# Middle attention: transposes of the probabilities one frame behind the scores, weighing two frames behind, in place of two and three

## The chip, the cores and the metric

The kernel runs as one program on one core of a Trainium2 chip. The metric is the device time of an execution in microseconds; the time of a kernel is the median of its runs.

## What is computed

The reference takes x of 8 batches x 256 tokens x 128 features through three residual blocks, each on the layer-normalised x: half of a feed-forward block, an attention block, and half of the same feed-forward block again.

```python
x = x + 0.5 * _L0_ffn_ref(_layernorm(x, axis=-1), ...)
x = x + _L0_attn_ref(_layernorm(x, axis=-1), ...)
x = x + 0.5 * _L0_ffn_ref(_layernorm(x, axis=-1), ...)
```

`_L0_ffn_ref` holds an attention of its own (16 heads of 64, rotary, a window of 128, a sink) and a mixture of 32 experts of which each token takes 4. `_L0_attn_ref`, the middle attention, is the one that the change touches:

```python
scores = jnp.einsum('bhqd,bhkd->bhqk', qs, ks_full).astype(jnp.float32) * sem_scale + jnp.einsum('bhqd,bhkd->bhqk', qg, kg_full).astype(jnp.float32) * geo_scale
scores = jnp.where(mask[None, None], scores, NEG)
probs = jax.nn.softmax(scores, axis=-1).astype(v.dtype)
out = jnp.einsum('bhqk,bhkd->bhqd', probs, v_full)
out = out.transpose(0, 2, 1, 3).reshape(b, t, H * v_hd)
return out @ wo
```

There are 16 heads, with 4 semantic, 4 rotary and 8 value dimensions each; the mask is causal, and each head has one more key, the null key, that every query sees.

## The kernel before

The program goes through five stages: attention of the first layer, its experts, the middle attention, attention of the last layer (its first frames mixed with the last of the middle attention), its experts. `walk` writes that order out once for every engine, and each engine's queue is filled by a function of its own that follows it, so each engine has a fixed order of instructions and waits on semaphores.

**Units and frames.** An attention is cut into units: a round takes two batches, a batch two tiles of 128 queries, a tile four groups of four heads, so a batch has eight units. Units of an even tile see 128 keys, units of an odd tile 256. A frame is one turn of the loop: `Layer.frame` makes its plan, and the functions `run` of the engines fill the queues from it. In frame s, counted in units:

- PE computes the scores of unit s (`mid_scores`, L888 adds the mask, L893 multiplies query and keys) into one of two pairs of banks in turn. Unit s may overwrite its pair when unit s-2 is through the exponential.
- DVE takes the row maxima of unit s (`row_max`, L1191), ACT the exponentials with their sums (`exps`, L1503, four activations, `exp_done` behind the last).
- PE transposes the probabilities of unit s - lag (`turn_probs`, L909): four transposes into one bank for an even tile, eight into two banks for an odd one. They wait for `exp_done` of that unit. DVE copies the first bank to `pT` (`copy_pT`, L1196), ACT the second (`copy_pT1`, L1519).
- PE weighs the values with the probabilities of unit s - lag - 1 (`weigh`, L937), with the `pT` of either engine. The four units of a tile add into one bank, that of the result; after the fourth, ACT copies it to `yraw` (`copy_y`, L1535) and so frees it.

`Layer.lag` is 1 in the attention of the first and last layer and 2 in the middle one. `run` of ACT places `copy_pT1` before the exponentials of the frame where the lag is above 1, and after them where it is 1:

```python
                    if copies and L.lag > 1:
                        k, s = frame.unit(L.lag)
                        copy_pT1(k, s)
                    if frame.unit(0):
                        k, s = frame.unit(0)
                        exps(k, s)
                    for kk, lt in at_slot(frame, (4, 8, 12, 16)):
                        sink_exp(kk, lt)
                    if copies and L.lag == 1:
                        k, s = frame.unit(L.lag)
                        copy_pT1(k, s)
```

**Steps.** Around this pipeline each frame has steps at fixed slots, the lag set aside: for the next batch, in frames 4 to 7 of a batch, the transposed input (`turn_x`, L788, ACT's copy L1496), two rope products (L798, read by DVE at L1163, added up by POOL), two value products (L803, copied by DVE at L1176), two null products (L806); for each tile the spreading of the inverse sums (`spread`, L825, read by DVE at L1240 and L1243) and the projection (`project`, L832, added to x by DVE at L1251). The first step of a frame stands ahead of the scores or between their two halves, the others at its end. In frame 1 of a batch DVE also forms the normaliser (L1216 to L1222), adds the gathered answers of the experts (`combine`, L1293) and takes the statistics (L1094); in frame 2 it normalises (L1118), for which POOL takes a root (L1680). POOL gathers the answers (L1738) and spreads the keys by head (L1666).

**Side banks.** Four banks of PSUM serve all steps, transposes and results. `Board.take` gives each use the bank that its own clock has free first, by the assumed times in `HOLD_US` and `FRAME_US`, and notes the semaphore by which the user before it frees the bank; PE waits for this ahead of the first matmul of the use. So whenever a use stands at another place in the order, all banks after it can be given out in another way, those of the last layer's attention too.

Of the kernel before, what the change touches and what calls it, by code (L numbers as in the profile page):

```python
# [163 lines left out]
class Signals:  # L164
# [3 lines left out]
    def __init__(self, sems, past):  # L168
        self.sems, self.past = sems, past
# [82 lines left out]
class Layer:  # L252
# [5 lines left out]
    def __init__(self, ffn, signals, board, begin):  # L258
        self.ffn, self.signals, self.board, self.begin = ffn, signals, board, begin
        self.ropes = 1 + G if ffn else 2  # L260
        self.width = DH if ffn else VD
        self.values = KV * DH if ffn else P


        self.lag = lag = 1 if ffn else 2

        rope = [("rope", i) for i in range(self.ropes)]
        value = [("value", 0), ("value", 1)]
        self.front = [("turn_x", 0)] + (rope + value if ffn else
                                        rope + value + [("null", 0), ("null", 1)])  # L270

        at = [-1, 0, 1, 2, 3, 4, 5, 6] if ffn else [4, 5, 5, 6, 6, 7, 7]
        self.halves = 2 if ffn else 1
        self.slots = UNITS + (15 if ffn else 5)
        steps = [[] for _ in range(self.slots)]

        for lt in range(4):
            for half in range(self.halves):
                steps[4 * lt + (6 if ffn else 7)].append((0, "spread", self.halves * lt + half))
            steps[4 * lt + 8].append((0, "project", lt))  # L280
            if ffn:
                steps[4 * lt + 10].append((0, "turn_h", lt))
                steps[4 * lt + 11].append((0, "gate", lt))
        fronts = {}
        for b in range(1, BATCH):
            k = (b - 1) // 2
            for step, slot in zip(self.front, at):
                fronts.setdefault(8 * (b - 1) + slot, []).append((k, (b - 2 * k,) + step))


        self.fronts, self.steps = fronts, steps
        self.plan, self.side = [], []
        self.turned, self.result = {}, {}
        self.ahead = [step for k, (b, *step) in fronts.pop(-1, [])]
# [1570 lines left out]
```

How the kernel before makes its waits and increments, by code:

```python
        @block.sync  # L648
# [28 lines left out]
            load(mk[:, :], masks, loaded_second)  # L677
            load(stream[:, 4:TILES, :], tokens[:, 4:TILES, :], loaded_third)
            load(tb[:, T_MID:T_ID], table[:, T_MID:T_ID], loaded_third)
            for half in range(2):
                for kind in range(2):
                    load(wm[:, 0:M_V].rearrange("p (m b c) -> p b m c", m=4, b=4)[:, 2 * half + kind, :, :],
                         mid_w[:, 0:M_V].rearrange("p (m b c) -> p b m c", m=4, b=4)[:, 2 * kind + half, :, :], loaded_third)
            for side in range(2):
                load(wm[:, M_V:M_O].rearrange("p (g s c) -> p s g c", g=G, s=2)[:, side, :, :],
                     mid_w[:, M_V:M_O].rearrange("p (s g c) -> p s g c", s=2, g=G)[:, side, :, :], loaded_third)
            sp.wait_ge(permuted, 128)
            load(wm[:, M_O:M_END], by_half, loaded_third)
            load(null_v[:, :], null_by_half, loaded_third)
# [4 lines left out]
                def swap_pairs(b, i):  # L695
                    r = L.ropes * b + i
                    sp.wait_ge(*S.at("sine_ready", r + 1))
                    for n in range(2):
                        sp.dma_start(swapped[n:P:2, r % RING, :], rot_b[1 - n:P:2, r % RING, :])\
                            .then_inc(S[f"swapped{r % RING}"], 16)
# [26 lines left out]
            def experts(number):  # L728
                S = moe[number]
                L = layers[2 * number]
                sp.wait_ge(pads_zero, 16)
                sp.wait_ge(*S.at("plan_step", 4))
                def row_offsets(g):
```

## Time and profile before

| | |
|---|---|
| median of 3 runs | 1206.99 us (1205.78 to 1208.49) |
| profiled execution, its own time | 1207.14 us |
| its span, first to last instruction | 1205.2 us |
| mean granted clock of TensorE | 0.936 |
| busy PE / DVE / ACT / POOL | 985.2 / 826.1 / 558.7 / 546.2 us |
| matmuls, weight loads on PE | 7868 each |
| middle attention, first scores to last weighing | 494 to 718 us |

Busy times are sums over all stages; each stage has its own limit, so the stage is to be read by itself. The time of a matmul row in a timeline runs from its start to a modelled end, and the next may start before that; the distance of two starts says how long a piece holds PE. The number in brackets behind a row is the time that the engine stood idle before it, with the instruction that ended it. Times of a timeline count from the start of the span. All the rows below that lie between 535 and 562 us belong to two batches in the middle of the stage, which repeats every 26 us.

### The profile page before, as it was taken

To read this page: it belongs to the slowest core of one execution; us is meant where nothing else is said; L and a number is where in the kernel's file an instruction comes from. 1 tells how busy PE (TensorE), PEld (TensorE's weight loads), DVE (VectorE), ACT (ScalarE), POOL (GpSimd) and SP (SyncE) were. 2 spreads that over 40 slices of the span, in tenths; PEclk is the share of its full clock that TensorE was granted. 3 is DMA by queue.
4 is the path that set the end of the run, shared out by engine and by line. 5 is a ranking of instruction groups with operands and counts; after the bars stand their busy time and mean duration, and the time that the engine had idled before them with its cause. 6 is when DMAs were issued, how large, how long until landed. Compare 5 with 4: busy or idle time off the path is not lost.

```text
span 1205.2 us, 25061 instructions
## 1 busy us (share of the span) xinstructions
PE 985.2 (82%) x7868; PEld 710.6 (59%) x7868; DVE 826.1 (69%) x2032; ACT 558.7 (46%) x2140; POOL 546.2 (45%) x715
## 2 busy tenths in 40 slices
PE   2699999999866994799999989999999988387750
PEld 1466676666545884455555556676666765276640
DVE  4678898889543654588788878898889865143334
ACT  0256555555632331366666545655655565132210
POOL 0324564555542002655443232364555544367772
PEclk9699999999987998799999989999999999699985
DMA  8212232211003553100000011232221100133315
GB/s 238 88 51 81 85 112 87 67 41 52 28 19 81 143 150 89 31 21 24 24 19 13 19 44 45 82 112 85 89 75 50 58 20 24 54 93 95 96 48 174
DMA packets 98733, 84.60 MB, mean 70 GB/s; under 512 B 18408, under 2 KB 81525, under 8 KB 98608
## 3 DMA queue, kind: packets, MB, share of 16 engines
q1 hardware_dynamic: 70224, 56.42, 15.5%
q0 software_dynamic: 9216, 17.34, 4.6%
q10 hardware_dynamic: 19168, 9.25, 2.8%
q8 instruction: 69, 1.13, 0.4%
q14 instruction: 56, 0.46, 0.1%
HBM read 39.22 MB, written 24.91 MB: 53 GB/s over the span
## 4 chain that ended last, share of the span: by engine, by line
PE 48%; POOL 14%; issue 14%; DVE 12%; SPq 5%; ACT 4%; DMA 3%; POOLq 0%; DVEq 0%
PE ps L909 8%; PE ps L868 7%; PE ps L926 7%; PE ps L798 6%; POOL answers L1814 4%; PE ps L832 4%; POOL swapped L1738 4%; PE ps L1013 3%; PE ps L820 3%; PE ps L860 3%; ACT prob L1503 3%; DVE shift L1191 3%; POOL shared L1666 2%; DVE xn L1118 2%; PE ps L1030 2%
## 5 line engine op out<-in xcount | busy, mean ns | idle before, releaser
L1503 ACT ACTIVATE prob<-ps,shift 128x128 f32<-128x128 f32 (+1 forms) x768 | 311.9, 421 | 109.5 <-DVE shift L1191 108.7
L1191 DVE TENSOR_REDUCE shift<-ps 128x4 f32<-128x512 f32 (+1 forms) x192 | 182.3, 950 | 36.4 <-PE ps L868 24.8
L909 PE MATMUL ps<-tb,prob 128*128 128x128 f32 x1152 | 169.1, 283 | 0.0
L909 PEld LDWEIGHTS ps<-tb,prob 128*128 128x128 f32 x1152 | 124.9, 142 | 61.9 <-issue 55.4
L1503 ACT ACTIVATION_READ_ACCUMULATOR prob<-ps,shift 128x1 f32 x768 | 158.5, 206 | 0.0
L1196 DVE COPY pT<-ps 128x512 f32<-128x512 f32 x192 | 131.4, 684 | 32.6 <-PE ps L909 32.5
L1729 POOL DMA_INDIRECT routed<-row_out,row_at x128 | 128.9, 1007 | 28.2 <-issue 23.8
L1532 ACT ACTIVATE yraw<-ps 128x256 f32<-128x256 f32 x128 | 49.0, 383 | 156.8 <-PE ps L926 156.5
L926 PE MATMUL ps<-pT,v 128*64 128x256 f32 x768 | 112.2, 398 | 11.6 <-issue 8.6
L868 PE MATMUL ps<-keyT,qT 64*128 64x256 f32 (+1 forms) x1024 | 121.0, 356 | 0.0
L1814 POOL DMA_INDIRECT answers<-yraw,qT x96 | 94.4, 983 | 51.4 <-issue 28.0
L1738 POOL DMA_INDIRECT swapped<-by_block,spot x64 | 62.4, 975 | 114.0 <-DMA by_block<-yraw 98.3
L868 PEld LDWEIGHTS ps<-keyT,qT 64*128 64x128 f32 x1024 | 79.2, 190 | 40.3 <-issue 32.8
L1013 PE MATMUL ps<-shared,prob 128*128 x384 | 96.9, 398 | 0.0
L1428 DVE COPY prob<-ps 128x512 f32<-128x512 f32 x48 | 33.2, 691 | 91.3 <-PE ps L1022 91.3
L1650 POOL TENSOR_TENSOR qT<-rot_a,swapped 128x512 f32<-128x512 f32 x64 | 81.4, 1274 | 24.9 <-issue 14.2
L798 PE MATMUL ps<-xT,wf 128*128 128x256 f32 x320 | 86.9, 399 | 5.3 <-ACT xT L1493 2.9
L1138 DVE SCALAR_TENSOR_TENSOR rot_b<-ps,bias_col,tb 128x256 f32<-128x256 f32 x160 | 69.7, 477 | 30.2 <-PE ps L798 22.0
L1591 ACT ACTIVATE prob<-ps,col 128x512 f32<-128x512 f32 x48 | 33.0, 687 | 116.9 <-PE ps L1003 116.9
L1013 PEld LDWEIGHTS ps<-shared,prob 128*128 128x128 f32 x384 | 73.3, 201 | 9.0
L926 PEld LDWEIGHTS ps<-pT,v 128*64 128x64 f32 x768 | 46.4, 137 | 50.6 <-issue 30.8
L1138 DVE SCALAR_TENSOR_TENSOR rot_a<-ps,bias_col,tb 128x256 f32<-128x256 f32 x160 | 69.2, 474 | 0.0
(166 smaller groups left out, 1736.6 us busy)
## 6 DMA issues: line engine op xcount, KB each, us to landing
swapped<-rot_b SPq DMA_DIRECT2D x160, 128.0 KB, 2.1
qT<-routed SPq DMA_DIRECT2D x192, 68.0 KB, 1.9
shared<-in_w_up SPq DMA_DIRECT2D x32, 256.0 KB, 3.2
by_block<-yraw ACTq DMA_DIRECT2D x24, 256.0 KB, 2.3
shared<-in_w_down SPq DMA_DIRECT2D x32, 128.0 KB, 2.9
shared<-answers SPq DMA_DIRECT2D x8, 512.0 KB, 7.2
routed<-nothing ACTq DMA_DIRECT2D x1, 2244.0 KB, 10.3
routed<-row_out,row_at POOLq DMA_INDIRECT x128, 2.4
```

Source lines behind the costliest of these rows:

```text
L798: last = pe.matmul(misc[:, n * T:(n + 1) * T], w[:, 0:P], xT[:, :], start=True, stop=True)
L868: last = pe.matmul(ps[:, bank + side, T * n:T * n + keys(lt)], qT[rows, j, 2 * g + n, q0:q0 + P], keyT[rows, j, g // 2, 0:keys(lt)], start ...
L909: last = pe.transpose(ps[:, BANK_SIDE + bank, h * P:(h + 1) * P], prob[:, s % 4, h, c * P:(c + 1) * P], ident)
L926: last = pe.matmul(y[DH * side:DH * side + DH, 0:2 * P], v[:, j, c, at:at + DH], pT[:, s % 2, c, 2 * P * side:2 * P * side + 2 * P], start ...
L1013: last = pe.matmul(to, eT[:, g % 2, b, :], weights[:, bass.ds(at[b], 2 * DFF)], start=True, stop=True)
L1138: last = dve.scalar_tensor_tensor(to[:, r % RING, n * T:(n + 1) * T], misc[:, n * T:(n + 1) * T], bias_col[:, blk + n:blk + n + 1], angle, ...
L1191: dve.tensor_reduce(shift[:, lt % 2, 4 * g:4 * g + 4], score_view(L, s, lt), AX.X, ALU.max, negate=True)\
L1196: dve.tensor_copy(pT[:, s % 2, 0, :], ps[:, BANK_SIDE + L.turned[k, s][0][0], :]).then_inc(S["pT_ready"], 1)
L1503: last = act.activation(prob[:, s % 4, h, 0:keys(lt)], score_view(L, s, lt)[:, h, :], ACT.Exp, bias=shift[:, lt % 2, one:one + 1], accum_o ...
L1729: pool.indirect_dma_start(routed, bass.IndirectOffsetOnAxis(row_at[:, lt, n:n + 1], 0), row_out[:, lt, n, :], None).then_inc(S[f"sent{lt}" ...
L1738: pool.indirect_dma_start(answer[:, b % 2, n // TOPK, n % TOPK * D:(n % TOPK + 1) * D], None, by_block, bass.IndirectOffsetOnAxis(spot[:, ...
L1814: pool.indirect_dma_start(answers, bass.IndirectOffsetOnAxis(rows_in[:, g % XSLOTS, b, R_ID:R_ID + 1].bitcast(U32), 0), ey[:, g % YSLOTS, ...
```

## The change

The lag of the middle attention is 1 as in the other two. Nothing else is edited; what stands at other places follows from it.

```diff
-        self.lag = lag = 1 if ffn else 2
+        self.lag = lag = 1
```

Three places on PE's queue show what moves. In each, `x8` and the like say how often a row repeats, and the bracket names the semaphores that it waits for (`exp_done` of ACT's exponentials, `pT_ready` and `pT1_ready` of the copies of the transposes by DVE and ACT, `yraw_ready` of ACT's copy of a result, `x1_ready`, `rot_ready` and `v_ready` of DVE's reading of a projection, a rope or a value product). Scores of frame 1 of a batch, with what follows them, before:

```order
L888 MATMUL ps<-mk 128x2x128 [waits mid_exp_done]
L888 MATMUL ps<-mk 128x2x128
L893 MATMUL ps<-shared,mid_q 128x2x128 [waits mid_k_ready,mid_q_ready]
L893 MATMUL ps<-shared,mid_q 128x2x128
L909 MATMUL ps<-tb,prob 128x128 [waits mid_x1_ready,mid_exp_done]
L909 MATMUL ps<-tb,prob 128x128 x3
L909 MATMUL ps<-tb,prob 128x128 [waits mid_pT_ready]
L909 MATMUL ps<-tb,prob 128x128 x3
L937 MATMUL ps<-pT,shared 32x128 [waits mid_v_ready,mid_pT1_ready,mid_pT_ready]
L937 MATMUL ps<-pT,shared 32x128 x7
```

and with the change:

```order
L888 MATMUL ps<-mk 128x2x128 [waits mid_exp_done]
L888 MATMUL ps<-mk 128x2x128
L893 MATMUL ps<-shared,mid_q 128x2x128 [waits mid_k_ready,mid_q_ready]
L893 MATMUL ps<-shared,mid_q 128x2x128
L909 MATMUL ps<-tb,prob 128x128 [waits mid_x1_ready,mid_exp_done]
L909 MATMUL ps<-tb,prob 128x128 x3
L937 MATMUL ps<-pT,shared 32x128 [waits mid_v_ready,mid_pT1_ready,mid_pT_ready]
L937 MATMUL ps<-pT,shared 32x128 x7
```

The eight transposes of the odd tile's last unit were here; now they stand a frame earlier, and the four of the even tile's first unit have their place. The frames 2 and 3 read alike before and after, but their transposes are those of the unit one later, so that `exp_done` is waited for at a value higher by one.

The second part of frame 5, before:

```order
L909 MATMUL ps<-tb,prob 128x128 [waits mid_pT_ready,mid_exp_done]
L909 MATMUL ps<-tb,prob 128x128 x3
L937 MATMUL ps<-pT,shared 32x128 [waits mid_v_ready,mid_pT_ready]
L937 MATMUL ps<-pT,shared 32x128 x3
L798 MATMUL ps<-xT,wm 128x256 [waits mid_xT_ready,mid_x1_ready]
L798 MATMUL ps<-xT,wm 128x256
```

and with the change:

```order
L909 MATMUL ps<-tb,prob 128x128 [waits mid_pT_ready,mid_exp_done]
L909 MATMUL ps<-tb,prob 128x128 x3
L909 MATMUL ps<-tb,prob 128x128 [waits mid_x1_ready]
L909 MATMUL ps<-tb,prob 128x128 x3
L937 MATMUL ps<-pT,shared 32x128 [waits mid_v_ready,mid_pT_ready]
L937 MATMUL ps<-pT,shared 32x128 x3
L798 MATMUL ps<-xT,wm 128x256 [waits mid_xT_ready,mid_yraw_ready]
L798 MATMUL ps<-xT,wm 128x256
```

Here the odd tile's first unit is transposed now, and its eight transposes use two banks; and the second rope product (L798) has another bank, whose user before it is the result of the even tile, freed by ACT's copy to `yraw`.

The second part of frame 6, before:

```order
L888 MATMUL ps<-mk 128x2x128 x2
L909 MATMUL ps<-tb,prob 128x128 [waits mid_rot_ready,mid_exp_done]
L909 MATMUL ps<-tb,prob 128x128 x3
L909 MATMUL ps<-tb,prob 128x128 [waits mid_rot_ready]
L909 MATMUL ps<-tb,prob 128x128 x3
L937 MATMUL ps<-pT,shared 32x128 [waits mid_v_ready,mid_pT_ready]
L937 MATMUL ps<-pT,shared 32x128 x3
L803 MATMUL ps<-wm,xT 128x128 [waits mid_yraw_ready]
```

and with the change:

```order
L888 MATMUL ps<-mk 128x2x128 x2
L909 MATMUL ps<-tb,prob 128x128 [waits mid_rot_ready,mid_exp_done]
L909 MATMUL ps<-tb,prob 128x128 x3
L909 MATMUL ps<-tb,prob 128x128 [waits mid_pT1_ready]
L909 MATMUL ps<-tb,prob 128x128 x3
L937 MATMUL ps<-pT,shared 32x128 [waits mid_v_ready,mid_rot_ready,mid_pT1_ready,mid_pT_ready]
L937 MATMUL ps<-pT,shared 32x128 x7
L803 MATMUL ps<-wm,xT 128x128 [waits mid_pT_ready]
```

The weighing is that of an odd tile now, with eight matmul instructions in place of four (the profile counts each twice), and it takes the bank of a new result. The second value product (L803) waited for the copy to `yraw`; now it has the bank that the first four transposes of this same frame wrote, and waits for DVE's copy of it.

On DVE the copies of `pT` follow their units without a change of place in the frame; on ACT the copies L1519 stand behind the exponentials of their frame instead of ahead of them, in frames 5, 6, 7 and 0 instead of 6, 7, 0 and 1. `copy_y` stands ahead of the exponentials as before, in frames 1 and 5 instead of 2 and 6. SP and POOL keep every instruction in its place.

## Rows read from the trace of the kernel before

**Rows 1.** Table by stage: us, PE, PEld, DVE, ACT, POOL busy, PEclk, DMA, GB/s.

```profile
548.00:574.00 26.00, 24.17 (x220) 14.52 (x219) 21.28 (x58) 16.70 (x74) 13.77 (x13) 1.00 0.08 22
```

**Rows 2.** Timeline of PE: start, busy us, line, form, count [idle before <-releaser].

```profile
535.87 1.13 PE L893 MATMUL ps<-shared,mid_q 64*128 64x512 f32 x4
...
537.47 1.04 PE L909 MATMUL ps<-tb,prob 128*128 128x128 f32 x8
538.44 0.43 PE L937 MATMUL ps<-pT,shared 128*32 128x128 f32 x8
539.26 0.49 PE L803 MATMUL ps<-wm,xT 128*128 128x128 f32 x2 [0.40 <-ACT yraw L1535]
...
542.16 0.64 PE L937 MATMUL ps<-pT,shared 128*32 128x128 f32 x16
...
552.53 0.66 PE L909 MATMUL ps<-tb,prob 128*128 128x128 f32 x4
...
554.75 1.13 PE L893 MATMUL ps<-shared,mid_q 64*128 64x512 f32 x4
...
557.19 0.49 PE L832 MATMUL ps<-wm,yT 128*128 128x128 f32 x2
557.73 1.13 PE L893 MATMUL ps<-shared,mid_q 64*128 64x512 f32 x4
558.79 1.13 PE L798 MATMUL ps<-xT,wm 128*128 128x256 f32 x4
...
559.97 0.60 PE L909 MATMUL ps<-tb,prob 128*128 128x128 f32 x4
560.50 0.42 PE L937 MATMUL ps<-pT,shared 128*32 128x128 f32 x8
560.86 1.13 PE L798 MATMUL ps<-xT,wm 128*128 128x256 f32 x4
561.92 1.13 PE L893 MATMUL ps<-shared,mid_q 64*128 64x512 f32 x4
```

**Rows 3.** Chain that ended last, middle attention: start us, us, what.

```profile
547.68 5.89 issue
```

**Rows 4.** Waits, 522 to 626 us: who waited for whom, us, times, longest.

```profile
POOL rstd L1680 <- DVE powers L1103: 23.7, 4, 5.9
...
PE ps L937 <- DVE pT L1196: 4.3, 4, 1.1
...
PE ps L803 <- ACT yraw L1535: 1.6, 4, 0.4
```

**Rows 5.** Timeline of DVE, same columns.

```profile
536.38 0.41 DVE L1163 TENSOR_TENSOR rot_a<-ps,tb 128x256 f32<-128x256 f32 x1
...
538.32 1.21 DVE L1191 TENSOR_REDUCE shift<-ps 128x4 f32<-128x1024 f32 x1
539.46 0.67 DVE L1196 COPY pT<-ps 128x512 f32<-128x512 f32 x1
...
550.01 1.79 DVE L1293 TENSOR_TENSOR xr<-swapped,xr 128x256 f32<-128x256 f32 x4
...
552.47 0.69 DVE L1191 TENSOR_REDUCE shift<-ps 128x4 f32<-128x512 f32 x1
...
555.46 0.68 DVE L1191 TENSOR_REDUCE shift<-ps 128x4 f32<-128x512 f32 x1
...
560.03 0.42 DVE L1163 TENSOR_TENSOR rot_a<-ps,tb 128x256 f32<-128x256 f32 x1 [1.08 <-PE ps L798]
```

**Rows 6.** Timeline of ACT, first exponential of units 2 and 3.

```profile
553.20 0.37 ACT L1503 ACTIVATE prob<-ps,shift 128x128 f32<-128x128 f32 x1 [1.43 <-DVE shift L1191]
...
556.17 0.37 ACT L1503 ACTIVATE prob<-ps,shift 128x128 f32<-128x128 f32 x1 [1.47 <-DVE shift L1191]
```

**Rows 7.** Timeline of PE at the change to the last layer.

```profile
708.09 0.66 PE L788 MATMUL ps<-tb,hh 128*128 128x128 f32 x2 [1.77 <-DVE hh L1123]
...
708.97 1.91 PE L909 MATMUL ps<-tb,prob 128*128 128x128 f32 x8
```

## The prediction

> **What bounds the kernel now.** I read first the table by stage, to see which stretch the change can touch. The middle attention runs from about 494 to 718 us, and the 26 us windows inside it are alike; in one of them PE is busy 24.17 us, DVE 21.28, ACT 16.70 and POOL 13.77, at full granted clock [rows 1]. One batch is eight frames (0 to 3: an even tile, 128 keys, "short"; 4 to 7: an odd tile, 256 keys, "long"), and it takes 561.92 - 535.87 = 26.05 us, from the scores of one frame 6 to those of the next [rows 2]. The chain that ended last runs here through POOL and a long piece of "issue" [rows 3]. The waits say what that piece is: POOL sits until DVE has `powers` (23.7 us in four batches) [rows 4]. That is a wait inside the same loop, and POOL is idle for half of it, so POOL is no bound. What counts is the queue of PE, where one piece begins as the one before ends. It stands still in few places: 4.3 us in four batches before the weighing in frame 3, for the copy of `pT`, and 1.6 us before the second value product of frame 6, for ACT's copy of `yraw` [rows 4], so 1.07 and 0.40 us a batch; the scores of frame 5 come right behind an exponential as well (below).
>
> **What the change moves.** Nothing is added or removed: 7,868 matmuls stay 7,868. PE's transposes of unit s now stand in frame s+1, the weighing in frame s+2; DVE's and ACT's copies follow, ACT's behind the frame's exponentials instead of ahead of them. No DMA, and nothing on SP's or POOL's queue, moves. The planner gives out the four side banks anew. I name T a unit's transposes, W its weighing, E(s) the moment at which exp of unit s is done.
>
> **Step 1, frames 2 to 4: the exponential gets in front of T.** In frame 1 DVE adds the gathered answers and takes statistics (it starts at 550.01), so the row maximum of unit 2 starts only at 552.47 [rows 5], exp(2) at 553.20 [rows 6], and the scores of frame 4, which wait for E(2) already today, start at 554.75 [rows 2]: E(2) lets PE go 1.55 us after the first exponential starts and 2.28 us after the row maximum does. Today T in frame 3 starts at 552.53 [rows 2], 2.2 us earlier, since it is unit 1's. After the change it is unit 2's, and must stand until 2.28 us after the row maximum. Behind it lie T, 0.53 us (559.97 to 560.50), and W, 0.36 us (560.50 to 560.86) [rows 2], then frame 4's scores: 2.28 + 0.53 + 0.36 + 0.05 for the restart = 3.22 us after the row maximum, against 2.28 today: **+0.94 us** at that point. The wait for the copy of `pT` goes (it lies inside the new one).
>
> **Step 2, frames 4 and 5.** The row maximum of unit 3 starts 2.99 us after that of unit 2 (552.47 to 555.46) [rows 5]; it stands behind DVE's own normalisation, which PE does not delay. exp(3) starts at 556.17 [rows 6], and PE's scores of frame 5 start 1.56 us later, at 557.73 [rows 2]: today E(3) just gates them. After the change T, W and the projection stand between E(3) and these scores: 0.53 + 0.36 + some 0.40 (an estimate: its busy 0.49 less 0.09 of overlap [rows 2]) + 0.05 = **+1.34 us**. This contains the 0.94 of step 1; it is not added to it.
>
> **Step 3, what frames 0 and 1 give back.** T is eight transposes for a long unit, 0.97 us (537.47 to 538.44), four for a short one, 0.53 [rows 2]. Frame 1 now has T of the short unit 0 in place of the long unit 7: 0.44 us less before DVE's copy, after which its answers and statistics come. With some 0.1 us more, my choice, because exp(0) and exp(1) no longer stand behind ACT's copy of `pT`, I take the row maximum of unit 2 to come 0.55 us earlier after frame 0's start. Frames 0 to 4 together: 1.34 - 0.55 = **+0.8 us**.
>
> **Step 4, frames 5 and 6: moved work and two bank waits.** The eight transposes now come in frame 5 (+0.44), and the weighing of sixteen matmuls in frame 6 instead of 7: busy 0.64 (542.16) against 0.42 (560.50) [rows 2], +0.2. The second rope product of frame 5 gets the bank of the even tile's result, which ACT frees by copying `yraw`. Today W's start to the release is 0.82 us (538.44 to 539.26), 0.40 of it a wait, at the value product [rows 2]; this wait moves to the rope product, +0.4 to 0.47. The value product of frame 6 in turn gets the bank that the transposes just before it wrote, and waits for DVE's copy of it. DVE comes late: rope products start 1.24 us ahead of DVE's reading of them (558.79 [rows 2] to 560.03 [rows 5]); from there rope, normaliser, value copy, row maximum and `pT` copy take from 536.38 to 539.46 + 0.67, 3.75 us [rows 5]. So the bank is free 5.04 us after the second rope product starts. PE needs until then 1.06 (rope, 560.86 to 561.92), 1.60 (scores, value, mask, 535.87 to 537.47) and 0.97 [rows 2], and some 0.6 for the larger W: 4.2. Wait: 0.8 in place of 0.40. Sum: 0.44 + 0.2 + 0.45 + 0.4 = **+1.5 us**.
>
> The Trainium skill ("Perfetto Trace Analysis", Optimizing Tensor Performance) wants independent groups of matmuls to rotate through PSUM banks so that emptying one overlaps the next. By it this term would be the whole of DVE's copy, 0.67 [rows 5], against nothing today, +0.7 instead of +0.4 a batch and +2 us in all; the trace parts from it, since today's plan, which rotates, waits 0.40 all the same.
>
> **Sum.** Frames 7 and 0 show the same waits before and after. Batches 1 to 6: 6 x (0.8 + 1.5) = 13.8. Batch 0 has no long unit behind it and no projection in frame 4: I take half of step 1, 0.45, and 1.5: 1.95. Batch 7 prepares no further batch, and its frames mix with the last layer's, whose DVE work leads: 0, with the waits there as its bound (PE waited 1.77 us in one place [rows 7]), so -2 to +4. Together +15.8 us on the profiled execution's 1207.14, which is 0.15 above the median of 1206.99: **1223 us**.
>
> Bounds. Low: only the exponential's wait counts (steps 1 to 3: 0.45 + 6 x 0.8 = 5.2) and the moved work (7 x 0.64), less the 0.40 that goes (7 x 0.40): +7, 1214. High: step 3 gives nothing (+3.3) and the seam costs 4: +23, 1230.
>
> **Rivals.**
> A. *Only the new wait, banks free in time*: 1214 as worked out. It needs DVE's queue of frame 6 to be shorter than 3.75 us; for it: a late PE leaves DVE time. 13%.
> B. *The wait takes the place of the old one*, and the rest is absorbed: 1207. PE's waits are small and DVE and ACT have 4.7 and 9.3 us idle in a window [rows 1]; but E(3) gates the scores of frame 5 today to within 0.05 us, which leaves no slack. 4%. The Trainium skill ("Perfetto Trace Analysis", Identifying the Most-Contended Engine) has PE's headroom judged by its weight loads, not its matmul time; weight loads fill 14.52 of 26 us [rows 1], so by that PE has much room and this rival would win. The starts, piece after piece, speak against it.
> C. *Faster*: the `pT` and `yraw` waits vanish (1.47 x 7 = 10.3 us: 1197) with nothing in their place. It decides if E(2) comes before PE reaches T in frame 3; it would have to come 2.2 us sooner than the rows have it. 4%.
> D. *The clock falls*: a wait of some 1.6 us in frame 3 sits between waits of 0.8 and 0.4. After waits of that size at 708 us eight transposes took 1.91 us instead of 1.04 [rows 2, 7]. If PE ran its 3.2 us of frames 3 to 5 at half speed in six batches: +19 more, 1242. Against it: today's 1.07 leaves the clock whole [rows 1]. 5%. The Trainium skill ("TensorE: Matmul & The Clock Gate", What's actually happening) has the low clock as the resting state that activity lifts; the rule leaves this open here.
>
> **How the numbers follow.** Forecast 70%, A 13, D 5, B 4, C 4, and 4 for slower by another way. The range of 1213 to 1230 holds the forecast with its bounds and A. Faster by over 0.2% (2.4 us, about what a measurement of this kernel tells from no change) 0.04, within 0.04, slower 0.92.
>
> **What would show it.** The batch should grow from 26.05 to about 28.3 us, PE busy staying 24.2. In frame 3 PE should wait about 1.6 us at L909 for ACT's `prob`, in frame 2 about 0.8, in frame 4 about 0.4; the 1.07 before L937 should be gone; L798's second product should wait about 0.45 for `yraw`, L803's second about 0.8 for `pT`. I am wrong if the frames stay at 26 us (C or B), if L798 and L803 do not wait (A), or if the windows show a granted clock below 1.00 (D); also if the difference lies outside 494 to 718 us.

## The result, and the profile after

The changed kernel takes **1224.34 us** (median of 4 runs, 1220.37 to 1226.42) against 1207.74 us (1205.78 to 1211.78) of the kernel before beside it: a ratio of 1.0124, with an interval from 1.0105 to 1.0143. It is slower by 16.6 us, where 1223 with a range of 1213 to 1230 was forecast. Its profiled execution took 1225.08 us, with a span of 1222.9 us, 17.7 more than before. PE's instructions are as many (7868) and its busy time grew from 985.2 to 989.3 us, so most of the added time is waits. One execution of all that stand behind this document is left out of the ratios: one of the ten of act_copy_behind_lag2 took 2410.91 us.

**The stage.** Table by stage of the changed kernel, to read against [rows 1]:

```profile
548.00:574.00 26.00, 22.57 (x210) 13.52 (x208) 20.46 (x53) 14.38 (x64) 11.43 (x13) 1.00 0.08 20
600.00:626.00 26.00, 22.64 (x198) 13.24 (x197) 18.51 (x53) 14.90 (x66) 13.06 (x12) 0.93 0.08 22
```

All engines do less in 26 us than before, since a batch now takes longer than that. The last row has a granted clock of 0.93, which no such window of this stage had before.

**One batch.** Timeline of PE in the changed kernel, the places that answer to [rows 2]:

```profile
542.13 1.13 PE L893 MATMUL ps<-shared,mid_q 64*128 64x512 f32 x4
...
546.54 1.13 PE L893 MATMUL ps<-shared,mid_q 64*128 64x512 f32 x4
...
557.52 0.66 PE L909 MATMUL ps<-tb,prob 128*128 128x128 f32 x4 [0.83 <-ACT prob L1503]
...
561.21 0.66 PE L909 MATMUL ps<-tb,prob 128*128 128x128 f32 x4 [1.50 <-ACT prob L1503]
...
562.15 1.13 PE L893 MATMUL ps<-shared,mid_q 64*128 64x512 f32 x4
...
564.18 0.66 PE L909 MATMUL ps<-tb,prob 128*128 128x128 f32 x4 [0.32 <-ACT prob L1503]
...
565.54 1.13 PE L893 MATMUL ps<-shared,mid_q 64*128 64x512 f32 x4
...
569.58 1.13 PE L798 MATMUL ps<-xT,wm 128*128 128x256 f32 x4 [0.40 <-ACT yraw L1535]
570.64 1.13 PE L893 MATMUL ps<-shared,mid_q 64*128 64x512 f32 x4
...
574.63 0.49 PE L803 MATMUL ps<-wm,xT 128*128 128x128 f32 x2 [0.78 <-DVE pT L1196]
575.05 1.13 PE L893 MATMUL ps<-shared,mid_q 64*128 64x512 f32 x4
```

From the scores of one frame 6 to those of the next it is 570.64 - 542.13 = **28.51 us**, against 26.05. PE starts the scores of frame 7 at 546.54; in the kernel before they start at 539.68:

```profile
539.68 1.13 PE L893 MATMUL ps<-shared,mid_q 64*128 64x512 f32 x4
```

The five bracketed waits are the new plan's: 0.83, 1.50 and 0.32 for the exponentials of units 1 to 3 in frames 2 to 4, 0.40 for the bank of the second rope product, 0.78 for that of the second value product. The 1.07 before the weighing in frame 3 is gone.

**Who waits.** Waits of the changed kernel from 522 to 626 us, to read against [rows 4]:

```profile
PE ps L909 <- ACT prob L1503: 10.3, 11, 1.5
...
PE ps L803 <- DVE pT L1196: 2.4, 3, 0.8
```

PE's row at L909 is new: 11 waits in some four batches, on the exponentials. The one at L803 waited for ACT before and waits for DVE now.

**What did not move.** Timeline of DVE in the changed kernel, to read against [rows 5]:

```profile
558.92 0.69 DVE L1191 TENSOR_REDUCE shift<-ps 128x4 f32<-128x512 f32 x1
...
561.91 0.68 DVE L1191 TENSOR_REDUCE shift<-ps 128x4 f32<-128x512 f32 x1
```

The row maxima of units 2 and 3 stand 2.99 us apart, as before. PE starts T in frame 3 2.29 us after the first of them (561.21 - 558.92), where the scores of frame 4 stood 2.28 after it before. Timeline of ACT in the changed kernel, the first exponential of unit 3:

```profile
562.63 0.37 ACT L1503 ACTIVATE prob<-ps,shift 128x128 f32<-128x128 f32 x1 [1.47 <-DVE shift L1191]
```

**A clock that falls.** The prediction gave its rival D, in which the clock falls, 5%. Timeline of PE in the changed kernel, frame 3 of a later batch:

```profile
618.23 0.89 PE L909 MATMUL ps<-tb,prob 128*128 128x128 f32 x4 [1.50 <-ACT prob L1503]
619.05 0.66 PE L937 MATMUL ps<-pT,shared 128*32 128x128 f32 x8
619.63 2.08 PE L893 MATMUL ps<-shared,mid_q 64*128 64x512 f32 x4
```

and its table by stage, in windows of 4 us there:

```profile
616.00:620.00 4.00, 2.50 (x19) 1.36 (x20) 3.69 (x11) 1.86 (x10) 2.43 (x3) 0.81 0.05 15
620.00:624.00 4.00, 4.00 (x24) 1.84 (x24) 1.73 (x5) 1.83 (x10) 1.25 (x2) 0.76 0.16 36
```

Behind the wait of 1.50 us the clock goes to its lower level, and four score matmuls take 2.08 us instead of 1.13. The batch takes 29.51 us instead of 28.51. Another does so at 676 us; the other four of the six measured batches keep 28.51.

**The edges of the stage.** Timeline of DVE in batch 0, of the kernel before:

```profile
497.28 0.69 DVE L1191 TENSOR_REDUCE shift<-ps 128x4 f32<-128x512 f32 x1 [1.01 <-PE ps L893]
497.89 1.79 DVE L1293 TENSOR_TENSOR xr<-swapped,xr 128x256 f32<-128x256 f32 x4
...
500.35 0.69 DVE L1191 TENSOR_REDUCE shift<-ps 128x4 f32<-128x512 f32 x1
```

and of the changed kernel:

```profile
497.70 0.69 DVE L1191 TENSOR_REDUCE shift<-ps 128x4 f32<-128x512 f32 x1 [1.01 <-PE ps L893]
499.43 0.69 DVE L1196 COPY pT<-ps 128x512 f32<-128x512 f32 x1 [1.04 <-PE ps L909]
500.04 1.79 DVE L1293 TENSOR_TENSOR xr<-swapped,xr 128x256 f32<-128x256 f32 x4
...
502.50 0.69 DVE L1191 TENSOR_REDUCE shift<-ps 128x4 f32<-128x512 f32 x1
```

In frame 1 of batch 0 DVE had nothing between the row maximum of unit 1 and the answers. Now the first copy of `pT` stands there and waits 1.04 us for T of unit 0, which itself waits for E(0). The row maximum of unit 2 comes 2.15 us later (1.84, counted from the first scores of the stage), and with it everything up to frame 4.

At the end of the stage it is the reverse. Timeline of PE there, the changed kernel, against [rows 7]:

```profile
728.91 0.41 PE L788 MATMUL ps<-tb,hh 128*128 128x128 f32 x2 [1.90 <-DVE hh L1123]
...
729.38 1.16 PE L909 MATMUL ps<-tb,prob 128*128 128x128 f32 x8
730.47 0.64 PE L937 MATMUL ps<-pT,shared 128*32 128x128 f32 x16
...
732.88 0.64 PE L937 MATMUL ps<-pT,shared 128*32 128x128 f32 x16
```

and the kernel before, where the stage ends:

```profile
714.70 1.10 PE L909 MATMUL ps<-tb,prob 128*128 128x128 f32 x8
715.73 0.65 PE L937 MATMUL ps<-pT,shared 128*32 128x128 f32 x16
...
718.77 0.64 PE L937 MATMUL ps<-pT,shared 128*32 128x128 f32 x16
...
720.88 1.13 PE L798 MATMUL ps<-xT,wf 128*128 128x256 f32 x4 [1.14 <-ACT yraw L1535]
```

From L788 to the last weighing it was 718.77 - 708.09 = 10.68 us, and is 732.88 - 728.91 = 3.97: the pipeline of the middle attention is one frame shorter, and what it held lies in the stretch before. The wait of 1.14 behind it is gone. The clock has a part in it that is not the change's: from L788 to the transposes at 714.70 before, and from L788 to the weighing at 732.88 now, PE does the same work. It took 6.61 us and takes 3.97, because before it ran at the lower clock (eight transposes in 1.91 us [rows 7], now 1.16). That is 2.6 us.

**The account.** Marks are the starts of the scores of frame 6 (L893) of batch 0 and of batch 6, the first scores of the stage, and scores of the last layer (L868) at 735.48 before and 751.35 after, which stand at the same place of the program.

| stretch | before | after | difference | forecast |
|---|---|---|---|---|
| start to first scores | 494.84 | 495.15 | +0.3 | 0 |
| batch 0, to frame 6 | 14.98 | 18.47 | +3.5 | 1.3 |
| frame 6 of batch 0 to that of 6 | 156.32 | 173.03 | +16.7 | 13.8 |
| from there to L868 | 69.34 | 64.70 | -4.6 | +0.6 |
| the rest | 469.7 | 471.5 | +1.8 | 0 |

The forecast's terms are divided at the same marks: of batch 0 the 0.45 and frame 5's share of step 4, then six whole batches, then frame 6 of the last of them, 0.6. The third row is 6 x 2.45 and twice 1.0 for the clock. Of the 1.8 in the last row 1.6 lies in one place of the last layer, behind a wait of 1.76 us for ACT's `row_out`, which the kernel before has at the same length. Timeline of PE there, of the kernel before:

```profile
985.72 1.97 PE L820 MATMUL ps<-tb,rinv 128*64 128x128 f32 x32
```

and of the changed kernel:

```profile
1002.17 2.95 PE L820 MATMUL ps<-tb,rinv 128*64 128x128 f32 x32
```

The window from 996 to 1006 us has a granted clock of 0.83 there, and that from 980 to 990 us before has 1.00. All eight traces with a lag of 1 (with those of the runs below) show slow matmuls at this place, and of the four with a lag of 2 only answers_split_lag2 does. So it may belong to the change; what in it would lower the clock there is open.

### The profile page after: what moved, and what is told of

Its sections match the earlier page's. It is cut to its first block, busy times and chain, and to the rows that moved or that the text cites. A ratio compares the mean times of both kernels' runs of the same rounds, so it can differ in the third digit from the quotient of the medians.

```text
span 1222.9 us, 25061 instructions
## 1 busy us (share of the span) xinstructions
PE 989.3 (81%) x7868; PEld 712.6 (58%) x7868; DVE 827.3 (68%) x2032; ACT 558.9 (46%) x2140; POOL 545.7 (45%) x715
## 3 DMA queue, kind: packets, MB, share of 16 engines
q8 instruction: 69, 1.13, 0.4%
## 4 chain that ended last, share of the span: by engine, by line
PE 49%; issue 13%; DVE 12%; POOL 12%; SPq 5%; ACT 4%; DMA 3%; POOLq 0%; DVEq 0%
PE ps L909 8%; PE ps L868 7%; PE ps L926 7%; PE ps L798 5%; PE ps L832 4%; POOL swapped L1738 4%; PE ps L1013 4%; PE ps L820 3%; POOL answers L1814 3%; ACT prob L1503 3%; DVE shift L1191 3%; PE ps L860 3%; SPq L749 2%; PE ps L1030 2%; DVE xn L1118 2%
## 5 line engine op out<-in xcount | busy, mean ns | idle before, releaser
L909 PE MATMUL ps<-tb,prob 128*128 128x128 f32 x1152 | 170.4, 284 | 20.1 <-ACT prob L1503 19.1
L909 PEld LDWEIGHTS ps<-tb,prob 128*128 128x128 f32 x1152 | 124.8, 142 | 85.6 <-issue 51.5
L868 PE MATMUL ps<-keyT,qT 64*128 64x256 f32 (+1 forms) x1024 | 119.8, 353 | 0.0
L868 PEld LDWEIGHTS ps<-keyT,qT 64*128 64x128 f32 x1024 | 78.5, 188 | 39.5 <-issue 32.1
L798 PE MATMUL ps<-xT,wf 128*128 128x256 f32 x320 | 84.7, 391 | 2.6 <-ACT xT L1493 2.3
L820 PE MATMUL ps<-tb,rinv 128*64 128x128 f32 x1024 | 67.3, 284 | 5.0 <-DVE pT L1196 5.0
```

Source lines behind the costliest of these rows:

```text
L798: last = pe.matmul(misc[:, n * T:(n + 1) * T], w[:, 0:P], xT[:, :], start=True, stop=True)
L820: last = pe.matmul(misc[DH * side:DH * side + DH, n * P:(n + 1) * P], rinv[:, lt % 2, h:h + 1].broadcast_to([P, DH]), ident, start=True, s ...
L868: last = pe.matmul(ps[:, bank + side, T * n:T * n + keys(lt)], qT[rows, j, 2 * g + n, q0:q0 + P], keyT[rows, j, g // 2, 0:keys(lt)], start ...
L909: last = pe.transpose(ps[:, BANK_SIDE + bank, h * P:(h + 1) * P], prob[:, s % 4, h, c * P:(c + 1) * P], ident)
```

## The experiments

Ten runs, each beside runs of the kernel before on its own chip; batch is the distance of two frames 6 at full clock.

| run | built on | median us | before us | ratio, interval | batch us |
|---|---|---|---|---|---|
| w_first_34 | change | 1220.02 | 1207.53 | 1.0086, 1.0053 to 1.0120 | 27.97 |
| bank_plan | change | 1219.56 | 1207.53 | 1.0079, 1.0049 to 1.0109 | 27.60 |
| answers_split_lag1 | change | 1216.68 | 1207.53 | 1.0072, 1.0047 to 1.0097 | 27.60 |
| answers_split_lag2 | before | 1204.16 | 1207.53 | 0.9960, 0.9946 to 0.9975 | 25.14 |
| act_copy_behind_lag2 | before | 1208.28 | 1209.09 | 0.9997, 0.9984 to 1.0010 | 26.05 |
| fill_wait_frame3 | change | 1224.71 | 1209.09 | 1.0129, 1.0110 to 1.0149 | 28.51 |
| lag1_three_edits | change | 1207.45 | 1209.09 | 0.9995, 0.9980 to 1.0010 | 26.10 |
| split_lag2_value_bank | before | 1199.47 | 1209.09 | 0.9927, 0.9907 to 0.9947 | 24.66 |
| first_copy_later | change | 1226.07 | 1207.50 | 1.0139, 1.0110 to 1.0168 | |
| change_again | change | 1227.38 | 1207.50 | 1.0158, 1.0134 to 1.0182 | |

### What stands between E and the scores: w_first_34

```diff
+  early = not L.ffn and frame.unit(0) and frame.unit(0)[1] % 8 in (3, 4)
+  if early and frame.unit(L.lag + 1):
+      k, s = frame.unit(L.lag + 1)
+      weigh(k, s, frame.weigh)
   if frame.unit(L.lag):
       k, s = frame.unit(L.lag)
       turn_probs(k, s)
-  if not L.ffn and frame.unit(L.lag + 1):
+  if not L.ffn and not early and frame.unit(L.lag + 1):
```

> The changed kernel, but in frames 3 and 4 of each batch PE weighs unit s-2 before it transposes unit s-1; banks and all else as in the change. Theory (the exponential stands in front of transposes, weighing and scores): the weighing, 0.36 us, goes into the wait, so the batch falls from 28.5 to 28.15 us, the wait at L909 in frame 3 from 1.50 to about 1.1; about 1221.5 us. Rival (the cost is in the bank waits and the moved work only): 28.5 us and 1224.

Timeline of PE of this kernel, frames 3 and 4:

```profile
590.60 0.43 PE L937 MATMUL ps<-pT,shared 128*32 128x128 f32 x8 [0.91 <-DVE pT L1200]
591.19 0.66 PE L909 MATMUL ps<-tb,prob 128*128 128x128 f32 x4 [0.17 <-ACT prob L1507]
...
594.17 0.65 PE L909 MATMUL ps<-tb,prob 128*128 128x128 f32 x4 [0.31 <-ACT prob L1507]
...
594.97 1.13 PE L893 MATMUL ps<-shared,mid_q 64*128 64x512 f32 x4
```

From the start of T(3) to the scores of frame 5 it is 0.80 us, against 565.54 - 564.18 = 1.36. The batch falls by 0.54, more than the 0.36 that W alone holds PE and that was expected, since T and the projection, now neighbours, each hold PE 0.1 us less. So what stands between E(3) and the scores does set the batch, as step 2 had it. In frame 3 the expectation missed: 1.1 us of wait was to be left at L909 and 0.17 is, since the weighing itself now waits 0.91 for DVE's copy of `pT`.

### The banks: bank_plan

The steps for the next batch take fixed banks in the middle attention:

```diff
  ...
+ if (kind, arg) == ("rope", 1):
+     bank = self.put["rope", 0]
+ elif (kind, arg) == ("value", 0):
+     bank = self.result[b // 2, 2 * (b % 2)][0]
+ elif (kind, arg) == ("value", 1):
+     bank = self.put["value", 0]
```

and the bank of the odd tile's result is that of `rope` 1, the bank of the transposes of unit 6 that of `value` 1.

> The changed kernel with four uses of side banks fixed by hand: the second rope product takes the first one's bank, the first value product the even tile's result bank, the second value product the first one's, the odd tile's result the second rope product's, and the transposes of unit 6 the second value product's. Theory (these bank waits are a cost of their own, 0.40 + 0.78 a batch): both go, a wait of some 0.2 us for E(6) appears in frame 7, the batch falls to about 27.5 us; 1217. Rival (the exponential alone sets the pace, the bank waits lie in its shadow): 28.5 us and 1224.

Timeline of PE of this kernel, frames 5 and 6 and frame 0 of the next batch (the same lines, 13 higher):

```profile
570.04 1.13 PE L811 MATMUL ps<-xT,wm 128*128 128x256 f32 x4
...
574.33 0.49 PE L816 MATMUL ps<-wm,xT 128*128 128x128 f32 x2
...
579.42 0.48 PE L845 MATMUL ps<-wm,yT 128*128 128x128 f32 x2 [0.40 <-DVE neg_null L1194]
```

Both bank waits are gone (1.18 a batch), and 0.40 of another, before the projection, for DVE's reading of a null product, has come with this plan, where 0.2 for E(6) was expected: the batch is 0.91 shorter, and the waits for the exponentials (0.84, 1.50, 0.32) are what they were. Rival A is thereby told apart from the forecast: the banks are not free in time, and had they been, the batch would have been 28.51 - 1.18 = 27.3. One of the six batches of this trace takes 28.68 us: behind the same wait of 1.50, at 673 us, its clock fell.

### Less DVE work ahead of unit 2: answers_split_lag1 and answers_split_lag2

Two of the four additions of L1293 move from frame 1 to frame 0, in the changed kernel and in the kernel before.

```diff
  ...
+ if not L.ffn:
+     for b, par in ahead_at(frame, 0):
+         combine(b, par, range(2))
  for b, par in norms_at(L, f, -5, 1):
      if not L.ffn:
-         combine(b, par)
+         combine(b, par, range(2, TOPK))
```

> The changed kernel, but two of the four additions of gathered answers on DVE are made in frame 0 of the batch and not in frame 1. Theory (the row maximum of unit 2, late on DVE, sets E(2) and E(3), and these the frames 3 and 4): 0.9 us earlier, so the batch is 27.6 us and the wait in frame 3 goes from 1.50 to 0.6; 1218. Rival (PE's own work sets the frames): 28.5.

> The kernel before with the same two additions in frame 0. Theory: the scores of frames 4 and 5 come 0.9 us earlier as well, the batch is 25.15 us in place of 26.05, the wait of 1.07 before L937 in frame 3 shrinks to under 0.3, 1201 us, and the distance to the same edit in the changed kernel stays 2.4 us a batch. Rival (the late row maximum is what makes the shorter lag dear): the distance shrinks to under 1.6 us.

Timeline of PE in answers_split_lag1, frames 2 and 3:

```profile
556.21 0.66 PE L909 MATMUL ps<-tb,prob 128*128 128x128 f32 x4 [0.84 <-ACT prob L1508]
...
558.98 0.66 PE L909 MATMUL ps<-tb,prob 128*128 128x128 f32 x4 [0.58 <-ACT prob L1508]
```

The wait in frame 3 falls from 1.50 to 0.58 and the batch with it, by 0.91; no other wait moves. The edit saves as much in the kernel before (26.05 to 25.14), where the wait before L937 in frame 3 falls from 1.07 to 0.16:

```profile
578.47 0.43 PE L937 MATMUL ps<-pT,shared 128*32 128x128 f32 x8 [0.16 <-DVE pT L1196]
```

The total of answers_split_lag2, 1204.16 us, is 3 us above the expected 1201. DVE's work in frame 1 sets the batch in both, the distance between the two lags stays 27.60 - 25.14 = 2.46 us, and the rival that the lag costs only because these additions stand in front of unit 2 is refuted.

### ACT's copy: act_copy_behind_lag2

```diff
- if copies and L.lag > 1:
-     k, s = frame.unit(L.lag)
-     copy_pT1(k, s)
...
- if copies and L.lag == 1:
+ if copies:
```

> The kernel before, lag 2, with one part of the change alone: ACT copies its half of pT behind the frame's exponentials instead of ahead of them. Theory (this part costs nothing; E(0) and E(1) come earlier but gate nothing, and the copies are still in time): 26.05 us a batch, 1207. Rival (the later copies hold up the weighing or the banks that they free): over 26.5 us a batch, 1211 or more.

The batch is 26.05 and the ratio 0.9997: at lag 2 this part of the change, by itself, does nothing.

### Filling the wait: fill_wait_frame3

```diff
+ fill = not L.ffn and s % 8 == 2
+ if fill:
+     (bank, owner), = L.turned[k, s]
+     pe.wait_ge(*owner[0].at(*owner[1:]))
+     for h in range(8):
+         pe.transpose(ps[:, BANK_SIDE + bank, h % 4 * P:(h % 4 + 1) * P], ident, ident)
  pe.wait_ge(*S.at("exp_done", UNITS * k + s + 1))
  ...
-         if owner:
+         if owner and not fill:
```

> The changed kernel with eight transposes of the identity into the bank that the transposes of unit 2 then overwrite, ahead of their wait for the exponential in frame 3: some 0.97 us of PE work laid into the wait of 1.50. The output is that of the change. Theory (the slow batches of 29.5 us in the changed kernel's profile come from the granted clock falling after that idle stretch, the rest from the waits themselves): every batch stays at 28.5 us, none at 29.5, no half-speed matmul between 520 and 700 us; 1222 with less spread. Rival (the clock falls for another reason): batches of 29.5 us as before.

Timeline of PE of this kernel, frame 3:

```profile
589.21 1.09 PE L908 MATMUL ps<-tb 128*128 128x128 f32 x8
590.77 0.66 PE L915 MATMUL ps<-tb,prob 128*128 128x128 f32 x4 [0.47 <-ACT prob L1509]
```

and its table by stage, where the changed kernel had 0.93:

```profile
600.00:626.00 26.00, 23.35 (x210) 13.86 (x209) 19.13 (x54) 15.88 (x70) 13.07 (x12) 1.00 0.08 21
```

With matmuls that nobody reads in 1.03 us of the wait, all six batches take 28.51 us to within 0.01, at a clock of 1.00. The wait itself costs the same, filled or not. The total did not fall to the expected 1222: from frame 6 of batch 0 to that of batch 6 this trace takes 171.04 us against 173.03, but the clock fell once at the change to the last layer, and from there to the last weighing it takes 48.28 against 46.23. The four executions lie within 1.5 us of each other, those of the change within 6.1.

Six quiet batches are little evidence by themselves. The wait of 1.50 us stands unfilled in four traces (the change, its repeat, bank_plan, first_copy_later), and there the clock fell in 7 of 24 batches (2, 3, 1 and 1); at that rate six quiet ones in a row come about once in eight times by chance. With the three other kernels of lag 1 whose waits in frame 3 are shorter (0.91 in w_first_34, 0.58 in answers_split_lag1, 0.17 in lag1_three_edits, none slow in 18 batches) it is 7 of 24 against 0 of 24. So the long idle stretch is very likely what lets the clock fall; the fill alone does not show it.

### All together at lag 1: lag1_three_edits

w_first_34, bank_plan and the split of the answers in one kernel.

> The changed kernel with the three edits of the runs before together: weighing first in frames 3 and 4, banks fixed by hand, two additions of answers in frame 0. Theory (the three costs are in different frames and add up: 0.54, 0.91, 0.91): 28.51 - 2.36 = 26.15 us a batch, about 1208. Rival (they hide each other): above 26.6.

The costs add: 28.51 - 0.54 - 0.91 - 0.91 = 26.15, and 26.10 was measured. Left are waits of 0.83 (frame 2), 0.17 and 0.31 for exponentials and 0.40 at the projection. It takes three repairs to bring the shorter lag back to where the longer one was, and one of them is no repair of the lag: splitting the answers saves the same 0.91 at lag 2. Against answers_split_lag2, with 25.14, the shorter lag still costs 0.96 us a batch. Of the 2.46 between the two lags the order of the weighing and the banks are thus 1.45 to 1.5, and the rest has not been taken away by any run.

### At lag 2: split_lag2_value_bank

answers_split_lag2, and the second value product in the bank of the first:

```diff
+ bank = self.put["value", 0] if not self.ffn and (kind, arg) == ("value", 1) else None
```

> The kernel before, lag 2, with two additions of answers in frame 0 and the second value product in the bank of the first one, so that it does not wait for ACT's copy of yraw. Theory: the bank wait of 0.40 us a batch goes, 25.14 - 0.40 = 24.74 us a batch, 3 us less than with the split alone, about 1201. Rival (DVE sets frames 6 and 7, the wait moves to the null products): 25.1.

Table by stage of this kernel:

```profile
548.00:574.00 26.00, 25.48 (x238) 15.28 (x230) 22.47 (x62) 17.19 (x75) 13.78 (x13) 1.00 0.08 22
```

PE is busy 25.48 of 26 us, and a batch has one bracketed wait left, 0.16 before L940. The batch is 24.66 us, as expected (24.74). At 1199.47 us this is faster than both kernels.

### The first copy: first_copy_later

```diff
+ if not L.ffn and f == 2:
+     copy_pT(0, 0)
...
- if frame.unit(L.lag):
+ if frame.unit(L.lag) and (L.ffn or f != 1):
```

> The changed kernel; in batch 0 alone DVE copies pT of unit 0 in frame 2, behind the row maximum of unit 2, and not in frame 1 ahead of the gathered answers. Theory (batch 0 cost more than the prediction had it because the answers now stand behind the copy of unit 0, whose transposes wait for E(0) at half clock; before, nothing stood there): the row maximum of unit 2 in batch 0 starts about 1.7 us earlier after the first scores, and the later batches stay at 28.5 us; 1222.5. Rival (the low clock of PE at the stage's start sets batch 0): under 0.5 us.

Timeline of DVE of this kernel, batch 0:

```profile
498.33 1.79 DVE L1293 TENSOR_TENSOR xr<-swapped,xr 128x256 f32<-128x256 f32 x4
...
501.12 0.69 DVE L1191 TENSOR_REDUCE shift<-ps 128x4 f32<-128x512 f32 x1 [0.37 <-PE ps L893]
```

The answers start at once, but the row maximum of unit 2 gains only 1.0 us, between the 1.7 of the theory and the 0.5 of the rival, as it then waits for PE's scores: these stand behind T(0), which runs at the lower clock (1.12 us for four transposes). In this trace PE then stayed at that clock until about 508 us, L788 stood at 508.14 (506.78 in the change), and the total did not fall. One later batch took 29.6 us, its clock lost behind the wait of 1.50. DVE's copy is thus a part of the cost of batch 0, T(0) ahead of the scores another; how they share it was not settled.

### The change once more: change_again

> The changed kernel once more, for a second trace. Theory: 28.5 us a batch, waits of 0.83, 1.50, 0.32 at L909, 0.40 at L798 and 0.78 at L803 to the last hundredth, some batches at 29.5 with half-speed matmuls behind the wait in frame 3, as many as the chance of the clock makes them; and no half-speed matmul at the change to the last layer. Rival (the slow batches have fixed places in the program): the same two batches slow again.

1.0158 against 1.0124 in the first set. The waits are the same. That the matmuls at the change to the last layer would not be slow was expected and did not come: the granted clock is 0.57 from 732 to 736 us. Timeline of PE of this trace, frame 3 of a batch that was at full clock in the first:

```profile
592.17 1.00 PE L909 MATMUL ps<-tb,prob 128*128 128x128 f32 x4 [1.50 <-ACT prob L1503]
...
593.68 2.08 PE L893 MATMUL ps<-shared,mid_q 64*128 64x512 f32 x4
```

and its table by stage there, a clock of 0.57 over 4 us:

```profile
592.00:596.00 4.00, 3.83 (x19) 1.60 (x20) 2.11 (x6) 1.61 (x10) 2.89 (x3) 0.57 0.12 33
```

From the scores of one frame 6 to those of the next it is 29.51, 28.51, 29.50, 28.51, 29.51 and 28.51 us. Three batches lose the clock, every second one, at 534, 592 and 650 us; in the first trace it was two, at 618 and 676. So the place is not the program's.

## Why the prediction held, and where it did not

**Steps 1 and 2** held in mechanism and size. The waits in frames 2, 3 and 4 were forecast at 0.8, 1.6 and 0.4 us and are 0.83, 1.50 and 0.32. T in frame 3 stands until 2.29 us after the row maximum, as worked out. From the first exponential of unit 3 to the scores of frame 5 it was 1.56 us and is 2.91: +1.35, against 1.34. w_first_34 takes work from that place, and the batch shortens; answers_split_lag1 brings the row maximum forward, and 0.92 of the 1.50 goes.

**Step 3** was mis-sized. From the scores of frame 7 to the row maximum of unit 2 it was 12.79 us (539.68 to 552.47) and is 12.38 (546.54 to 558.92): 0.41 given back, not 0.55. Steps 1 to 3 are then 0.94 a batch in place of 0.8. This is the whole of the difference between 2.3 and 2.45 us a batch. The 0.1 that I had added for ACT's copy is the likely part of it; act_copy_behind_lag2 has nothing come of that copy's place at lag 2.

**Step 4** held. Frame 5 grew from 4.19 us (557.73 to 561.92) to 5.10 (565.54 to 570.64), +0.91 against 0.44 + 0.45; frame 6 from 3.81 (535.87 to 539.68) to 4.41 (570.64 to 575.05), +0.60 against 0.2 + 0.4. The waits are 0.40 and 0.78, where 0.45 and 0.8 were forecast, and bank_plan takes both away. PE has the second bank 5.05 us after the second rope product starts (574.63 - 569.58); the working had 5.04.

**The sum** held in part by luck. By the rows of the account the misses are +0.3, +2.2, +2.9, -5.2 and +1.8 us: 2.0 in all, because terms missed in opposite directions. The steady batches, 14.7 us without the clock where 13.8 was forecast, were not luck.
- *Batch 0* was mis-sized: 1.3 up to frame 6 was forecast, 3.5 was measured. The working took half of a steady batch's step 1. It did not see that in batch 0 the answers stood behind no copy at all, so that step 3 has nothing to give back and the first copy is added ahead of them.
- *The seam* was mis-sized: 0 with bounds of -2 to +4 was forecast. Its row has -4.6 where +0.6 of frame 6 was due, so the seam itself is -5.2, outside the bounds. The working looked at the waits and not at what a pipeline one frame shorter leaves out: one frame's transposes (715.73 - 714.70 = 1.0), a weighing with the wait of 1.14 behind it (1.7 together), and 2.6 that is the clock there. The last part is no property of the change: the clock also fell at the seam in the repeat and did not in act_copy_behind_lag2. With it the repeat's row is -3.1 (66.21 against 69.34), -3.7 without frame 6, and so outside the bounds too.
- *The rest* was forecast as nothing outside 494 to 718 us and is 1.8, of which 1.6 is slow matmuls in the last layer. A difference outside the stage was one of the prediction's own signs of being wrong; it is a tenth of the whole.
- *Rival D* was held to be worth 19 us at 5%, with all six batches slow. By the prediction's own sign, a granted clock below 1.00 in the windows, it came in part: in two and in three batches of six, at 1.0 us each. As a mechanism it was right where it came; its price, half speed over 3.2 us of work, was too high by three, since only three pieces ran slow: T, W and the scores of frame 4, 0.89, 0.66 and 2.08 us against 0.66, 0.43 and 1.13, 1.4 more together, and the wait of 0.32 in frame 4 took up a part of it.

**Rivals A, B and C** are out: the bank waits are there (A), the batch grew (B), and E(2) comes after PE, not before (C). It is argued, not shown, that the batches that lose the clock make the spread of the changed kernel's runs; the narrow spread of fill_wait_frame3 fits it.

The share of weight loads, by which rival B was to win, was 56% before. In split_lag2_value_bank PE is busy 25.48 of 26 us and weight loads fill 15.28, 59% (14.52 before [rows 1]). The Trainium skill ("Perfetto Trace Analysis", Identifying the Most-Contended Engine) would see headroom in either; in this loop of small matmuls the starts, each where the piece before ends, told the bound.

## What to carry to other kernels

Where one engine works through its queue in order, a shorter lag puts the wait for another engine's chain in front of everything that stands behind it; ask what that chain started with, and whether the work behind is what the next round waits for. A moved step changes the use of shared banks as well: here 1.5 of the 2.45 us a batch came in frames 5 and 6, from moved work and banks. Steady cost times rounds is not the sum: the first round and the end of the pipeline need their own working, since a shorter pipeline gives back at its end.

## What the runs showed of the hardware

Behind a wait of 1.50 us in frame 3, with 0.83 before it and 0.32 behind, the granted clock fell to 0.57 to 0.81 in windows of 4 us of the change and its repeat, in some batches and not in others with the same waits: in 7 of 24 over four traces, at 1.0 to 1.1 us each. With 1.03 us of the wait filled by idle transposes it did not fall in any of six, and with waits of 0.91 us or less in frame 3 in none of 18 at lag 1. In the kernel before the waits of 1.07 us lowered it in none of six batches. The Trainium skill ("TensorE: Matmul & The Clock Gate", What's actually happening) has the low clock as the resting state that activity lifts; fill_wait_frame3 agrees with it, as far as six batches can: with work in the wait that nobody reads the clock stayed at 1.00.
